# Differential attention: key blocks of the value product in two column groups, summed by one product a head

## The diff under test

Even key blocks of a tile go to one group of 32 columns of TensorE (32 rows of bank 7), odd ones to the next; all 128 rows of bank 7 now belong to one head. ScalarE copies them out, and a product with a constant of ones and zeros adds even and odd and brings the head to query rows at once; it takes a turn of banks 5 and 6 within the next head, after its unit 3. ScalarE copies that sum, and GpSimd squares it, into the place of the head's used queries; the last head is squared by ScalarE. The 32 transposes and eight squares after the heads are gone. Tile 0 has no odd block, so its rows are zeroed once.

```diff
+C_SUM = C_IOTA + CAP
+    c[i, C_SUM + VP * (i // (2 * VP)) + i % VP] = 1.0
...
-def chunk_plan(last):
+def chunk_plan():
+    at, first, queries, sums = Q0CH, {}, {}, {}
+    for h in range(H):
+        for u, t in enumerate(TILES):
+            first[h, u] = at
+            at += (t + 4) // 4
+            if u in Q_AFTER and h < H - 1:
+                queries[h, Q_AFTER.index(u)] = at
+                at += 1
+            if u == SUM_AFTER and h > 0:
+                sums[h - 1] = at
+                at += 1
+    sums[H - 1] = at
+    return first, queries, sums
+SUM_AFTER = 3
...
 # GpSimd, after the eight units of head h
+                    if h > 0:
+                        pool.wait_ge(s_pt, 2 + SUMS[h - 1] + 1)
+                        a = att[:, h - 1, :, :, :].rearrange("p j g v -> p (j g) v")
+                        pool.tensor_tensor(asq[:, :, h - 1, :, :].rearrange("p k r d -> p k (r d)"), a, a, ALU.mult).then_inc(s_asq, 1)
...
 # ScalarE
                 def copy_head(h, hh):
                     act.wait_ge(s_pv, 2 + 8 * h + 8)
-                    rows = slice(64 * hh, 64 * hh + 64)
-                    act.activation(attT[rows, bass.ds((h - hh) // 2, 1), :, :].rearrange("p o t q -> p (o t q)"), pbank(7)[rows, :], ACT.Copy).then_inc(s_attev, 1)
+                    act.activation(parts[:, :], pbank(7), ACT.Copy).then_inc(s_attev, 1)
+                def copy_sum(h):
+                    i = SUMS[h]
+                    act.wait_ge(s_t, i + 1)
+                    bank = pbank(5 + i % 2)[:, 0:NT * VP]
+                    act.activation(att[:, h, :, :, :].rearrange("p j g v -> p (j g v)"), bank, ACT.Copy).then_inc(s_pt, 1)
+                    if h == H - 1:
+                        act.activation(asq[:, :, h, :, :].rearrange("p k r d -> p k (r d)"), bank.rearrange("p (k v) -> p k v", k=NT), ACT.Square).then_inc(s_asql, 1)
                 def head(h, hh, first, last):
                     for u in range(10 if last else 8):
+                        if u == 2 and not first:
+                            copy_head(h - 1, 1 - hh)
                         if u < 8 and (v := unit_at(h, hh, u, 1, first, last)):
                             exps(v[0], v[2], 1, v[3])
...
                             next_queries(*v)
-                        if u == 2 and not first:
-                            copy_head(h - 1, 1 - hh)
+                            if v[2] == SUM_AFTER and v[0] > 0:
+                                copy_sum(v[0] - 1)
...
-                for i in range(H // 2):
-                    act.wait_ge(s_att, i + 1)
-                    act.activation(asq[:, i, :], pbank(i), ACT.Square).then_inc(s_asq, 1)
+                copy_sum(H - 1)
...
 # TensorE
+                def sum_parts(h):
+                    i = SUMS[h]
+                    pe.wait_ge(s_attev, 1 + h + 1)
+                    pe.wait_ge(s_pt, i + 1)
+                    for j in range(4):
+                        mm = pe.matmul(pbank(5 + i % 2)[:, 2 * VP * j:2 * VP * (j + 1)], parts[:, j * P:(j + 1) * P], const[:, C_SUM:C_SUM + 2 * VP], start=True, stop=True)
+                    mm.then_inc(s_t, 1)
                 def values(h, hh, u, last):
...
-                    row = VP * (2 * hh + t // 4)
-                    o = ps[row:row + VP, 7, (t % 4) * P:(t % 4 + 1) * P]
                     for kb in range(t + 1):
-                        mm = pe.matmul(o, vst[hh][:, kb, :], pT[u % 2][:, kb * P:(kb + 1) * P], start=(kb == 0), stop=(kb == t))
+                        row = VP * (2 * (t // 4) + kb % 2)
+                        o = ps[row:row + VP, 7, (t % 4) * P:(t % 4 + 1) * P]
+                        mm = pe.matmul(o, vst[hh][:, kb, :], pT[u % 2][:, kb * P:(kb + 1) * P], start=(kb < 2), stop=(kb > t - 2))
...
-                for i in range(H // 2):
-                    for j in range(4):
-                        mm = pe.transpose(pbank(i)[:, j * P:(j + 1) * P], attT[:, i, j, :], ident)
-                    mm.then_inc(s_att, 1)
+                sum_parts(H - 1)
...
 # VectorE
+                dve.memset(ps[VP:2 * VP, 7, 0:P], 0.0).then_inc(s_attev, 1)
...
-                for i in range(H // 2):
-                    dve.wait_ge(s_asq, i + 1)
-                    ins = dve.tensor_reduce(ams[:, i * 2 * NT:(i + 1) * 2 * NT], asq[:, i, :].rearrange("p (k v) -> p k v", v=VP)[:, :, 0:HD], AX_X, ALU.add)
+                dve.wait_ge(s_asq, H - 1)
+                dve.tensor_reduce(am[:, :, 0:H - 1], asq[:, :, 0:H - 1, 0, :], AX_X, ALU.add)
+                dve.wait_ge(s_asql, 1)
+                link(dve.tensor_reduce(am[:, :, H - 1], asq[:, :, H - 1, 0, :], AX_X, ALU.add))
```

More of the change, by code:

```diff
@@ L66 @@
 C_IOTA = C_NOWHERE + 4
-C_ROPE = C_IOTA + CAP
+C_SUM = C_IOTA + CAP
+C_ROPE = C_SUM + 2 * VP
 C_END = C_ROPE + NT * 4 * 2 * HD
@@ L90 @@
 REUSE = [next(d for d in range(1, 17) if score_banks((k - d) % 16) & score_banks(k)) for k in range(16)]
-def chunk_plan(last):
[L95 to L106, removed]
+def chunk_plan():
[13 more added lines that the diff above has]
+SUM_AFTER = 3
 Q0CH = 2
+FIRST, QUERIES, SUMS = chunk_plan()
 WTS = 16 * (4 + 4 + P // HD)
@@ L124, in chunks_of, with first_chunk @@
     return (TILES[u] + 4) // 4
-def chunks_before(h, u, last):
-    return NCH * h + (FIRST_LAST if last else FIRST)[u] if u >= 0 else NCH * (h - 1) + FIRST[u + 8]
+def first_chunk(h, u):
+    return FIRST[h, u] if u >= 0 else FIRST[h - 1, u + 8]
 def shape_constants():
@@ L272, in build @@
             vst = [sba(f"vst{b}", [P, NT, VP]) for b in range(2)]
-            attT = normed[:, 0:H // 2 * 4 * P].rearrange("p (i j n) -> p i j n", i=H // 2, j=4)
-            an = xn.rearrange("p t (h d) -> p t h d", h=H)
-            asq = spare.rearrange("p (i n) -> p i n", i=H // 2)
+            att = normed[:, 0:H * NT * VP].rearrange("p (h j g v) -> p h j g v", h=H, j=4, g=2)
+            parts = sba("parts", [P, 4 * P])
+            an = spare[:, 0:NT * D].rearrange("p (t h d) -> p t h d", t=NT, h=H)
+            asq = qtok[:, :, :, 0, :, :]
             ams = sba("ams", [P, NT * H])
@@ L346, in build @@
         s_vstage = sem("values_staged")
-        s_att = sem("head_pair_transposed")
         s_e = sem("scores_ready")
@@ L359, in build @@
         s_attev = sem("head_copied")
-        s_asq = sem("head_pair_squared")
+        s_asq = sem("head_squared")
+        s_asql = sem("last_head_squared")
         s_ams = sem("mean_squares_ready")
@@ L711, in exps @@
                     if s == 0 and not (isinstance(h, int) and 8 * h + u < UB):
-                        act.wait_ge(s_t, Q0CH + chunks_before(h, u - UB, last) + chunks_of((u - UB) % 8))
+                        act.wait_ge(s_t, first_chunk(h, u - UB) + chunks_of((u - UB) % 8))
                     act.activation(ex[u % UB][s][:, 0:n], score_region(u, s)[:, 0:n], ACT.Exp,
@@ L720, in weights @@
                     t = TILES[u]
-                    i0 = (FIRST_LAST if last else FIRST)[u]
+                    i0 = FIRST[h, u]
                     for c in range(chunks_of(u)):
                         nb = min(4, t + 1 - 4 * c)
-                        act.wait_ge(s_t, Q0CH + NCH * h + i0 + c + 1)
+                        act.wait_ge(s_t, i0 + c + 1)
                         if c == 0:
@@ L732, in next_queries @@
                     if qc is not None:
-                        act.wait_ge(s_t, Q0CH + NCH * h + QCH[qc] + 1)
-                        act.activation(qst[1 - hh][:, qc * 512:(qc + 1) * 512], pbank(5 + QCH[qc] % 2), ACT.Copy).then_inc(s_pt, 1)
+                        i = QUERIES[h, qc]
+                        act.wait_ge(s_t, i + 1)
+                        act.activation(qst[1 - hh][:, qc * 512:(qc + 1) * 512], pbank(5 + i % 2), ACT.Copy).then_inc(s_pt, 1)
                 def copy_head(h, hh):
                     act.wait_ge(s_pv, 2 + 8 * h + 8)
-                    rows = slice(64 * hh, 64 * hh + 64)
-                    act.activation(attT[rows, bass.ds((h - hh) // 2, 1), :, :].rearrange("p o t q -> p (o t q)"), pbank(7)[rows, :], ACT.Copy).then_inc(s_attev, 1)
+                    act.activation(parts[:, :], pbank(7), ACT.Copy).then_inc(s_attev, 1)
+                def copy_sum(h):
+                    i = SUMS[h]
+                    act.wait_ge(s_t, i + 1)
+                    bank = pbank(5 + i % 2)[:, 0:NT * VP]
+                    act.activation(att[:, h, :, :, :].rearrange("p j g v -> p (j g v)"), bank, ACT.Copy).then_inc(s_pt, 1)
+                    if h == H - 1:
+                        act.activation(asq[:, :, h, :, :].rearrange("p k r d -> p k (r d)"), bank.rearrange("p (k v) -> p k v", k=NT), ACT.Square).then_inc(s_asql, 1)
                 def head(h, hh, first, last):
                     for u in range(10 if last else 8):
+                        if u == 2 and not first:
+                            copy_head(h - 1, 1 - hh)
                         if u < 8 and (v := unit_at(h, hh, u, 1, first, last)):
@@ L948, in scores @@
                     if u == 0 and s == 0:
```

(50 more changed lines are left out.)

## The program it belongs to

```python
energy = jnp.einsum('bqhad,bkhad->bahqk', qd, kd)        # two maps a head
...
scores = jax.nn.softmax(energy / np.sqrt(D), axis=-1)
diff = scores[:, 0] - lam * scores[:, 1]
diff = jnp.where(causal, NEG, diff)
diff = jax.nn.softmax(diff, axis=-1)
att = jnp.einsum('bhqv,bvhd->bqhd', diff, v)
att = att * jax.lax.rsqrt(jnp.mean(att * att, axis=-1, keepdims=True) + EPS) * rms_w
att = att * (1.0 - LAM_INIT)
return att.reshape(b, s, E) @ Wo
```

## Baseline

| what | value |
|---|---|
| time, median of three runs (range) | 800.96 us (798.21 to 802.17) |
| the profiled execution: time, span | 797.4 us, 795.6 us |
| TensorE busy (share of the span) | 702.0 us (88%) |
| VectorE busy | 600.9 us (76%) |
| ScalarE busy | 486.5 us (61%) |
| GpSimd busy | 400.5 us (50%) |

### One profiled run, no edit

The page is one execution under the profiler, slowest core; times in us unless marked ns, Lnnn a source line. Parts: engine busy times, 40 slices in busy tenths (PEclk is TensorE's granted clock), DMA queues, the critical chain, the costliest instruction groups (busy, mean ns, idle before and its releaser), DMA issues.

```text
span 795.6 us, 14603 instructions
## 1 busy us (share of the span) xinstructions
PE 702.0 (88%) x4876; PEld 588.5 (74%) x4876; DVE 600.9 (76%) x1515; ACT 486.5 (61%) x1132; POOL 400.5 (50%) x618
## 2 busy tenths in 40 slices
PE   4889999957769999999999999999995888999996
PEld 4689999954456677666767766676774758999996
DVE  5846675635969999999999999999996775666751
ACT  2235565521477888787887878888885134556551
POOL 1543224325536667676666766666761045432342
PEclk9989999986959999999999999999999769999999
DMA  9967648950000000000000000000000024875411
GB/s 206 349 196 220 196 139 248 253 143 9 0 1 2 1 1 1 2 1 1 1 1 2 2 1 2 1 1 1 2 1 1 27 73 153 241 207 165 142 18 14
DMA packets 47088, 60.17 MB, mean 76 GB/s; under 512 B 6351, under 2 KB 41377, under 8 KB 47008
## 3 DMA queue, kind: packets, MB, share of 16 engines
q1 hardware_dynamic: 38576, 51.01, 20.6%
q0 software_dynamic: 8448, 8.35, 5.8%
HBM read 44.67 MB, written 17.90 MB: 79 GB/s over the span
## 4 chain that ended last, share of the span: by engine, by line
PE 57%; DVE 14%; ACT 13%; issue 10%; POOL 3%; DMA 3%; POOLq 0%; SPq 0%; DVEq 0%; ACTq 0%
PE ps L997 9%; ACT exps_ L714 8%; PE ps L958 7%; DVE nmax L1255 6%; PE ps L875 5%; PE ps L876 5%; PE ps L877 5%; PE ps L972 5%; PE ps L859 4%; PE ps L858 4%; PE ps L857 4%; POOL dispatched L500 3%; DVE exps_ L1275 2%; ACT weightsT L728 2%; PE ps L810 1%
## 5 line engine op out<-in xcount | busy, mean ns | idle before, releaser
L714 ACT ACTIVATE exps_<-ps,nmax 128x1024 f32<-128x1024 f32 (+7 forms) x256 | 191.0, 746 | 46.9 <-DVE nmax L1255 46.7
L1255 DVE TENSOR_REDUCE nmax<-ps 128x1 f32<-128x1024 f32 (+7 forms) x256 | 190.7, 745 | 32.3 <-PE ps L959 32.3
L573 POOL TENSOR_SCALAR exps_<-exps_,zlam,zrec 128x1024 f32<-128x1024 f32 (+7 forms) x128 | 121.2, 947 | 114.9 <-DVE zrec L1261 113.2
L958 PE MATMUL ps<-kst,qst 128*128 128x512 f32 (+3 forms) x384 | 131.3, 407 | 24.1 <-ACT exps_ L714 23.2
L997 PE MATMUL ps<-weightsT,vst 128*32 128x128 f32 x1152 | 149.2, 275 | 0.3 <-ACT weightsT L728 0.3
L997 PEld LDWEIGHTS ps<-weightsT,vst 128*32 128x32 f32 x1152 | 115.2, 109 | 20.2 <-issue 11.0
L1179 DVE SCALAR_TENSOR_TENSOR hlo<-ps,hhi 128x320 fp32r<-128x320 f32 x128 | 62.8, 492 | 76.3 <-ACT hhi L640 76.2
L875 PE MATMUL ps<-w2hi,hhi 128*128 128x256 f32 x384 | 109.2, 284 | 0.9 <-ACT ysb L648 0.9
L876 PE MATMUL ps<-w2lo,hhi 128*128 128x256 f32 x384 | 107.7, 281 | 0.0
L877 PE MATMUL ps<-w2hi,hlo 128*128 128x256 f32 x384 | 107.7, 280 | 0.0
L972 PE MATMUL ps<-const,exps_ 128*128 128x128 f32 x576 | 98.1, 280 | 6.7 <-DVE exps_ L1275 6.7
(11 more groups left out here) (145 smaller groups left out, 1347.5 us busy)
## 6 DMA issues: line engine op xcount, KB each, us to landing
w1raw<-in_L_ffn_w SPq DMA_DIRECT2D x16, 1024.0 KB, 5.3
w2raw<-in_L_ffn_w SPq DMA_DIRECT2D x16, 1024.0 KB, 9.0
dispatched<-zeros SPq DMA_DIRECT2D x2, 2580.0 KB, 19.6
dsp<-dispatched SPq DMA_DIRECT2D x14, 258.0 KB, 5.1
dsp<-dispatched SPq DMA_DIRECT2D x14, 129.0 KB, 5.2
x<-in_L_attn_x SPq DMA_DIRECT2D x2, 512.0 KB, 5.2
x<-residual SPq DMA_DIRECT2D x8, 128.0 KB, 2.4
out<-x SPq DMA_DIRECT2D x2, 512.0 KB, 3.9
```

The source lines that it names most:

```text
L573: pool.tensor_scalar(e1, e1, zlam[:, b:b + 1], zrec[:, b, 1:2], ALU.mult, ALU.mult).then_inc(s_scaled, 1)
L714: act.activation(ex[u % UB][s][:, 0:n], score_region(u, s)[:, 0:n], ACT.Exp, bias=nmax[:, u % UB, s:s + 1], scale=1.0, accum_out=zsum[:, u ...
L958: pe.matmul(o[:, a:b], q, keys, start=True, stop=(b < n))
L1255: dve.tensor_reduce(nmax[:, u % UB, s:s + 1], score_region(u, s)[:, 0:n], AX_X, ALU.max, negate=True).then_inc(s_nm, 1)
```

## On the chip

New time over old: 1.0275, so slower.

The changed kernel took 822.13 us (median; 820.85 to 823.71) against 800.21 us in the same comparison: 1.0275 times as long, 95% interval 1.024 to 1.031. It is slower by 22 us.

What follows compares the result with a forecast made beforehand. It took TensorE and VectorE as both nearly full in the differential attention, with VectorE's maxima waiting for TensorE's scores. From 801 us it took 12 us off in the loop and 3 us after it: 786 us, range 774 to 799.

Steps and rivals of the forecast that it cites:

- instructions of different column groups overlap: Value product on TensorE: crossing groups at every key block, 0.06 us each, so 72 a head cost 4.3 us instead of 7.9.
- the 12 us that the prediction put down for the loop: Differential attention loop: 12 us of VectorE's idle time go; ScalarE's exponentials and extra use of two transpose banks hold the rest.
- VectorE's idle time ahead of the maxima: Score maxima in the attention loop: 32.3 us of VectorE's idle time end with TensorE's scores; at most that can go.
- 32 transposes and eight squares behind the last head: After the loop: 3.71 us and 4.03 us give way to one product, copy and square, about 2 us; 3 us less.
- A copy on ScalarE, about 0.4 us, and a square on GpSimd, about 0.6 us, both engines with room: Added work for the summed head, on two engines the prediction took to have room for it.
- TensorE's net is 2.6 us a head: Attention loop: TensorE's saving on value products after the summing product's about 1.0 us a head; 41 us in all.
- groups that don't overlap steadily: Strongest way to slower: the summing product's 1.0 us a head lands on a full TensorE, 16 us; slower had chance 0.11.
- the 808 us worked out for that way: Kernel time if groups don't overlap steadily: 16 us added, less 3 us after the loop and what waits absorb.

## Afterwards

### Why the prediction was wrong

It forecast 786 us and the kernel took 822.13, on the other side of the 801 us before. The main cause is the order of two new pieces of work on engines that work in order: on ScalarE the copy of a finished head stands ahead of exponentials that are ready, and on TensorE the summing product stands between the next head's scores and the transposes that the loop waits for. With the copy of the head moved behind the exponentials, the copy of the sum one step later, the product ahead of the scores, and all the work kept, the same change took 784.95 us, some 37 us less.

Point by point:

- That instructions of different column groups overlap, 0.06 us each instead of 0.110: right. They came 0.053 us apart. The kernel before with nothing but the alternating groups (and without the sum of their two parts) took 781.58 us, 19 us less, somewhat more than the 12 us that the prediction put down for the loop. The Trainium skill, in "TensorEngine Tiling (Array Packing)", section "Key Properties", says that different tiles can execute weight loads and products in parallel; the halved distance agrees.
- That VectorE's idle time ahead of the maxima (32.3 us before) bounds the gain: right; with the alternating groups alone 5.3 us of it were left, and 19 us came off the time.
- That 32 transposes and eight squares behind the last head give way to one product, one copy and one square, 3 us less: right, 2.9 us.
- "A copy on ScalarE, about 0.4 us, and a square on GpSimd, about 0.6 us, both engines with room": this is the step that failed. The sizes were right (0.38 and 0.61 us, for the sum's copy and its square), but room is a matter of where an engine stands, not of its busy share. The prediction put the move of the older copy, that of a finished head out of bank 7, at nothing, without a reason. That copy takes 0.60 us, as before, and in its new place made ScalarE stand and wait 2.3 us a head for the last value product, with a ready exponential behind it. Moved alone in the kernel before, it cost 31 us (831.39); moved back alone in the changed kernel, it gave 17.4 us (804.75).
- "TensorE's net is 2.6 us a head": this failed in the same way. The summing product's 1.06 us was set against the 3.6 us saved, as if TensorE's time were one sum. It stands behind a wait of 0.95 us and ahead of the transposes, so it came onto the loop whole. In the changed kernel with the copy of the head late, taking the sum out took the time from 804.75 to 786.69 us; with both of ScalarE's copies late, moving the product ahead of that wait took it from 803.01 to 784.95. The Trainium skill, in "TensorE: Matmul & The Clock Gate", section "The mechanism", says that products start and end strictly in order; the trace agrees, as the transposes behind the product start at 425.22 and end at 425.82 us, and the product at 424.32 and 425.38.
- The way that was named as the strongest to a slower time, groups that don't overlap steadily, didn't happen: the groups overlap, and the 822 us have another cause than the 808 us worked out for that way. The cost it named, the product's 1.0 us a head on TensorE, did come, but by the product's place, and it went when the product was moved.

How the parts add, as ratios to the time before: the alternating groups alone 0.976; the loss of the second half of bank 7, set against the shorter end, 0.008 more (the changed kernel without the sum and with the copy of the head late, 0.984); the sum in its place 0.022 more; the copy in its place 0.022 more; together 1.0275. In the profiled execution of the changed kernel some 3 us of the last part go with the clock: in three heads TensorE's granted clock was 0.50, its lower level (1.2 GHz), for about 3.5 us, and these heads took 26.2 us instead of 25.1.

The steps from head to head, by the starts of the runs of 16 value products, show the same: 23.3 us before, 22.2 with the alternating groups alone; 25.1 in the changed kernel, 24.0 with its copy of the head late, and 22.6 with that copy late and the sum taken out. With both of ScalarE's copies late it is 23.8 us, and with the product moved ahead 22.6 again: the product of 1.06 us cost 1.2 us a head behind the scores and nothing ahead of them. Where the 0.14 us arise isn't shown. That the 0.008, 0.4 us a head, is the lost half of bank 7 is read from the trace, where the next head's first value product waits 0.98 us for the copy; no run isolated it.

That the mended order, at 784.95 us, lands within about 1 us of the forecast is partly luck: the groups gave more than the 12 us, and the lost half of bank 7 took some back, which the prediction didn't count.

### What to carry to other kernels

An instruction added to a full loop is priced by what stands in front of it and behind it on its own engine: ask what it waits for, and what that is ready it holds up. A double buffer given up makes it tempting to copy early, but an early copy on an engine that works in order stops whatever is behind it; here the copy belonged behind the work that was ready, even though its reader then waited 0.98 us a head. Work that must go into the loop was cheapest inside a wait that the trace already showed on that engine: a product of 1.06 us a head cost 18 us over 15 heads in one place and nothing measurable a few instructions earlier.

### What the runs showed of the hardware

VectorE's busy time rose by 22 us with nearly the same work. The subtraction with maximum, which reads two maps from SBUF, grew from 802 to 985 ns in the mean. The form of 384 columns by itself (VectorE's groups by form, 250 to 590 us), first before, then after:

```profile
L1267 DVE CUSTOM_DVE_ANT_0 exps_<-exps_ 128x384 f32<-128x384 f32 x14 | 7.8, 554 | 0.0
```

```profile
L1297 DVE CUSTOM_DVE_ANT_0 exps_<-exps_ 128x384 f32<-128x384 f32 x13 | 11.6, 895 | 0.0
```

In the timeline of the changed kernel it falls into GpSimd's scaling of another unit (L581) and ends 0.41 us after that ends, while GpSimd's next instruction (L576), 0.29 us elsewhere, is stretched to 0.60 in turn:

```profile
423.13 0.87 POOL L581 TENSOR_SCALAR exps_<-exps_,zlam,zrec 128x640 f32<-128x640 f32 x1 [0.88 <-DVE zrec L1291]
423.47 0.94 DVE L1297 CUSTOM_DVE_ANT_0 exps_<-exps_ 128x384 f32<-128x384 f32 x1
423.96 0.60 POOL L576 TENSOR_SCALAR_AFFINE_SELECT exps_<-exps_ 128x128 f32<-128x128 f32 x1
```

So for most of their time the two took turns. The Trainium skill, in "SBUF — State Buffer", section "SBUF: two separate sides", describes it as an exclusive lock on a port pair that VectorE's instructions with two SBUF inputs share with GpSimd; the trace agrees in the main, though not to the 0.1 us: the 0.41 us behind the scaling are less than the 0.55 of the subtraction in the kernel before. So VectorE's busy time holds waiting, and the 73.3 busy us of the 80 from 300 to 380 us in the changed kernel aren't yet a full engine. Most of this growth isn't what made the change slower: the kernel before with the alternating groups alone, at 781.58 us, has the same subtraction at 905 ns in the mean, and the changed kernel with the product moved ahead, at 784.95 us, at 912. What the step from there to 985 ns costs, no run isolates.
